# Ternary rounding of three weight matrices: three VectorE passes per matrix in place of four

**Profiler page.** How to read it: one execution, slowest core, us unless ns; L and a number is a source line. 1 busy time by engine, 2 the same in 40 slices (tenths; PEclk the granted TensorE clock), 3 DMA queues, 4 the chain that set the end, 5 groups by cost and what they waited for, 6 DMA issues and landing times.

```text
span 1490.0 us, 41484 instructions
## 1 busy us (share of the span) xinstructions
PE 1377.3 (92%) x16706; PEld 1151.5 (77%) x16706; DVE 953.9 (64%) x3696; ACT 739.8 (50%) x2134; POOL 385.5 (26%) x616
## 2 busy tenths in 40 slices
PE   4789999999999999999999999999999999997947
PEld 3567796978879797878979697887969788794836
DVE  5857666676666667766666766666666766654532
ACT  1265636546463645646463654646364564634421
POOL 2041405041230505033050504214050412303010
PEclk8699999999999999999999999999999999997957
DMA  9410000010000001010000001000000100000000
GB/s 283 158 55 1 31 8 31 2 37 2 14 26 8 31 2 37 2 37 3 8 31 8 31 2 37 3 8 31 9 31 1 37 2 5 3 4 2 1 5 4
DMA packets 29127, 38.44 MB, mean 26 GB/s; under 512 B 12927, under 2 KB 23081, under 8 KB 28937
## 3 DMA queue, kind: packets, MB, share of 16 engines
q1 hardware_dynamic: 28936, 35.80, 7.4%
HBM read 33.69 MB, written 2.10 MB: 24 GB/s over the span
## 4 chain that ended last, share of the span: by engine, by line
PE 77%; DVE 12%; ACT 6%; issue 4%; POOL 1%; DMA 0%; SPq 0%; POOLq 0%; DVEq 0%
PE psx L543 32%; PE psx L761 7%; PE psx L897 6%; PE psx L961 5%; PE psx L829 4%; PE psx L767 3%; PE psx L708 3%; PE psx L755 2%; PE psx L636 2%; ACT mask L1049 2%; PE psx L746 1%; PE psx L645 1%; PE psx L955 1%; DVE LC L1473 1%; PE psx L588 1%
## 5 line engine op out<-in xcount | busy, mean ns | idle before, releaser
L1070 ACT ACTIVATE LB<-LB,stat_b 128x257 f32<-128x257 f32 x256 | 128.5, 504 | 65.3 <-DVE stat_b L1377 64.4
L429 POOL TENSOR_TENSOR ve_c<-ve_c,mhalf 128x1 f32<-128x1 f32 x32 | 17.3, 541 | 529.3 <-DVE ve_c L1238 529.3
L761 PE MATMUL psx<-LB 128*128 128x257 f32 x512 | 137.6, 391 | 1.5 <-DVE XN_b L1394 0.7
L543 PE MATMUL psx<-KR,LB 128*128 128x64 f32 x1024 | 131.7, 272 | 2.9 <-DVE stat_b L1377 1.3
L543 PEld LDWEIGHTS psx<-KR,LB 128*128 128x128 f32 x1024 | 124.8, 191 | 7.7 <-DVE stat_b L1377 6.7
L1377 DVE CUSTOM_DVE_ANT_0 LB<-mask,psx 128x257 f32<-128x257 f32 x256 | 104.4, 421 | 36.2 <-PE psx L761 35.6
L897 PEld LDWEIGHTS psx<-LC 32*32 32x32 f32 x7680 | 85.6, 109 | 46.7 <-issue 28.5
L897 PE MATMUL psx<-LC 32*32 32x32 f32 x7680 | 103.9, 198 | 14.0 <-DVE LC L1510 6.7
L1029 ACT ACTIVATE LA<-psx 128x256 f32<-128x256 f32 x48 | 18.4, 384 | 177.6 <-PE psx L543 177.6
L761 PEld LDWEIGHTS psx<-LB 128*128 128x128 f32 x512 | 86.5, 189 | 19.3 <-issue 7.4
L543 PE MATMUL psx<-W1m,XNT_c 128*128 128x176 f32 x512 | 99.0, 316 | 0.0
(11 more groups left out here) (259 smaller groups left out, 3274.3 us busy)
## 6 DMA issues: line engine op xcount, KB each, us to landing
CT<-in_ctxT SPq DMA_DIRECT2D x32, 514.0 KB, 4.5
xin<-in_x SPq DMA_DIRECT2D x16, 128.0 KB, 2.1
LB<-in_W_o SPq DMA_DIRECT2D x1, 2048.0 KB, 10.6
out<-XC SPq DMA_DIRECT2D x16, 128.0 KB, 1.7
W1m<-in_W1T SPq DMA_DIRECT2D x1, 1408.0 KB, 6.8
W2m<-in_W2T SPq DMA_DIRECT2D x1, 1408.0 KB, 10.3
W3m<-in_W3T SPq DMA_DIRECT2D x1, 1408.0 KB, 13.8
segi<-in_itok SPq DMA_DIRECT2D x64, 0.5 KB, 3.6
```

The costliest lines, as they stand in the source:

```text
L543: last = mm(o, lhs(c), rhs(c), start=c == 0, stop=c == n - 1)
L761: mm(PB[:, q, 0:T], QT[:, b, (2 * pb + q) * P:(2 * pb + q + 1) * P], KT[:, b], start=True, stop=True).then_inc(s["s_ps"], 1)
L1070: act.activation(EX[k % 2][:, q], EX[k % 2][:, q], ACT.Exp, bias=stat["b"][:, m:m + 1], scale=-1.0, accum_out=stat["b"][:, m + 2:m + 3]).t ...
```

**Old kernel.**

- time, median of 3 runs (lowest, highest): 1490.72 us (1488.52, 1491.47)
- the profiled execution: its own time / its span: 1491.79 us / 1490.0 us
- TensorE matmul busy, whole span: 1377.3 us, 92%
- VectorE / ScalarE / GpSimd busy, whole span: 953.9 / 739.8 / 385.5 us
- chain of waits that ended last, whole span: PE 77%, DVE 12%, ACT 6%
- VectorE busy, 40 to 60 us: 17.35 of 20 us
- TensorE busy and granted clock, 40 to 60 us: 11.89 of 20 us, 0.50
- TensorE busy and granted clock, 64 to 68 us: 4.00 of 4 us, 1.00

**Reference program.**

```python
def ternary_quant(w):
    s = jnp.mean(jnp.abs(w))
    q = jnp.clip(jnp.round(w / s), -1.0, 1.0) * s
    return w + jax.lax.stop_gradient(q - w)
w1q = ternary_quant(w1)
w3q = ternary_quant(w3)
w2q = ternary_quant(w2)
h1 = jnp.einsum('bsd,hd->bsh', x, w1q)
h3 = jnp.einsum('bsd,hd->bsh', x, w3q)
g = jax.nn.silu(h1) * h3
return jnp.einsum('bsh,dh->bsd', g, w2q)
```

**Change tried.** The two indicator passes now each compare and multiply by s, with two per-partition scalars in one tensor_scalar: `below` = (w < -s/2)·s and `above` = (w > s/2)·s. The third pass writes `above - below` straight into the matrix. The two passes that made the sign and the difference from w, and the one that added that difference to w, are gone. The first pass is no longer waited for by itself. The buffers, the places of the calls and what waits for them are the same.

```diff
                 m = mats[k]
                 above, below = quant
-                then(dve.tensor_scalar(below, m, scales[:, 6 + k:7 + k], None, ALU.is_lt))
-                then(dve.scalar_tensor_tensor(above, m, scales[:, 3 + k:4 + k], below, ALU.is_gt, SUB))
-                then(dve.scalar_tensor_tensor(above, above, scales[:, k:k + 1], m, MUL, SUB))
-                dve.tensor_tensor(m, m, above, ADD).then_inc(s["ternary"], 1)
+                dve.tensor_scalar(below, m, scales[:, 6 + k:7 + k], scales[:, k:k + 1], ALU.is_lt, MUL)
+                then(dve.tensor_scalar(above, m, scales[:, 3 + k:4 + k], scales[:, k:k + 1], ALU.is_gt, MUL))
+                dve.tensor_tensor(m, above, below, SUB).then_inc(s["ternary"], 1)
                 dve.wait_ge(s["ternary"], k + 1)
```

**After the run.** The kernel needs nearly the same time, 0.16% less.

| | before | after |
|---|---|---|
| median of 20 runs (lowest, highest) | 1491.41 us (1487.92, 1493.22) | 1488.12 us (1486.16, 1492.38) |
| ratio after / before | | 0.9984, 95% interval 0.9978 to 0.9991 |
| profiled execution: span | 1490.0 us | 1485.4 us |

The kernel became faster by 0.16%: 0.0016 · 1491 = 2.4 us, with an interval of 1.3 to 3.3 us. The two medians in the table lie 3.3 us apart, a ratio of 0.9978, which is the edge of that interval; the size of the gain is known no better than this.

What follows compares the result with a forecast made beforehand. TensorE sets the time overall, but the change acts in the first 65 us, where VectorE is busy 17.35 of 20 us. Path gains of 1.2, 0.3 and 1.0 us sum to 2.5 us, giving 1488.2 us, range 1485.4 to 1490.4.

Steps and rivals of the forecast that it cites:

- The price of the new passes: In each rounding on VectorE: two new passes at 1.05 us each, a rounding 3.9 us instead of 6.41 us.
- even two passes of 1.82 us: If two-scalar passes took 1818 ns, each call would save 1.0 us and the path still 2.3 us.
- The first two terms: Row maxima start at 42.22 instead of 43.40 us after call one, 1.2 us; scaling after call two, 0.3 us.
- The third term: After call three, gating starts when tanh ends, 61.43 instead of 62.86 us; TensorE is busy until 62.80: 1.0 us.
- That the gain reaches the end: Behind the roundings nothing has slack; the prologue's gain arrives almost whole, and the 16 tiles do the same work.
- The way to a slower kernel: Earlier weight loads and shifted first tile meet lanes worse, 0.2 us per tile on 16: 1491.5 us or more; slower: 0.04.

Runs made afterwards that it cites:

- a second trace: The changed kernel run once more, unaltered, against its own first trace: preparation stretch 44.30 us (first 44.42 us), up matmuls 7.62 us (7.75 us).

**Why the prediction was right, and where one step was too large.**

**Main cause.** The new rounding saves 2.5 us of VectorE time in each of three calls, 7.5 us, and the kernel became 2.4 us faster (ratio 0.9984, 0.9978 to 0.9991). The gain is that small because each call ran beside a chain of TensorE and ScalarE work that held up the next step until only 1.1, 0.3 and about 1 us before the call did. As soon as a call is shorter than that, the next step waits for the other engines. The trace of the changed kernel has three new waits of VectorE, 1.6, 2.4 and 1.7 us. Three runs show it directly: 1.76 us more per rounding made the kernel before 4.2 us slower (2.8 to 5.7); the same pass left the changed one where it was (0.9980, 0.9972 to 0.9989, of the kernel before); and leaving the rounding out altogether gave nothing further (0.9986, 0.9977 to 0.9995). The earlier loads of the last block's weights are excluded as a cause by the kernel without rounding, which issues them 3.3 us earlier still and gains nothing from it.

**The price of the new passes.** The prediction took 1.05 us for a two-scalar pass over 1536 elements, scaled from a row of 410 ns for 256 elements, which had two scalars, to one of 1012 ns for 1536, which had one. With two it took 1.07 us, and the old passes with two tensors and a scalar had taken 1.82 us. The prediction also held that even two passes of 1.82 us would have cost the path little; 1.76 us more per rounding, which cost the changed kernel nothing that its time shows and 0.2 us in the trace, bears that out. The Trainium skill, in VectorE: DVE Perf Modes, section "Mode 2×_2P — use both read ports for one tensor", says that an f32 tensor_scalar in SBUF doubles its rate through the second read port, and that an operation with two tensors cannot. The trace agrees for what an element adds: from 256 to 1536 elements a pass with one tensor and two scalars goes from 410 to 1073 ns, 0.52 ns for each, and one with two tensors from 420 to 1758 ns, 1.05 ns for each.

**The first two terms.** The prediction let each next step start when its TensorE input ends, and so took 1.2 us as the gain behind the first call and 0.3 us behind the second. The traces have 1.08 and 0.25 us, and a run with these two calls alone in the new form has the same.

**The third term was mis-sized.** The prediction took the whole break of 0.99 us that TensorE had in front of the last 16 of the 48 matmuls of the up projections, waiting for VectorE behind the third call, as gain. The break did go, but the stretch of the matmuls went from 8.24 us only to 7.75 us, a gain of 0.5 us (0.6 us in a second trace, 7.62 us). The failed step was to hold the matmuls' own time constant. TensorE's granted clock is 0.50, its 1.2 GHz level, in the roundings' stretch, and returns to 1.00, 2.4 GHz, during the up projections: 2.9 us after their start before, 4.5 us after it in the changed kernel. The lower level lasted 23.9 us in both, while the work in it had been pulled forward, so that more of the up matmuls ran at 1.2 GHz. With the third call alone in the new form, where nothing ahead of the up projections had moved, the clock rose 3.1 us after their start, the matmuls took 7.10 us, and the preparation stretch, from the first weight sum to the first tile's feed-forward residual, shrank by 1.13 us. With the first two calls alone in the new form the clock rose 4.7 us after the start, and the first 32 up matmuls took 6.1 us where they had taken 5.2 us; the wait behind the old third call hid that. The parts, 1.33 us for the first two calls and 1.13 us for the third, sum to 2.46 us, close to the 2.5 us of the prediction; together they gave 1.83 us (1.95 us in the second trace), and the missing 0.5 to 0.6 us is what the matmuls took longer. The last block's weights, which load beside the up matmuls in the changed kernel, do not explain it: at the upper level TensorE did 25 matmuls in 2.60 us with the DMA engines busy for 0.84 of the time, and before 20 in 2.20 us with none.

The rows for it, granted clock in the column before the last two, of the kernel before and of the changed one (us; busy of PE, PEld, DVE, ACT, POOL; clock; DMA share; GB/s):

```profile
36.70:60.40 23.70, 14.31 (x61) 9.18 (x62) 20.98 (x25) 6.63 (x22) 1.76 (x2) 0.50 0.33 99
60.60:62.80 2.20, 2.20 (x20) 2.00 (x18) 2.17 (x2) 0.38 (x1) 0.00 (x0) 1.00 0.00 0
```

```profile
35.50:59.20 23.70, 15.96 (x69) 10.83 (x70) 15.43 (x23) 6.70 (x21) 1.82 (x2) 0.50 0.45 117
59.40:62.00 2.60, 2.60 (x25) 2.60 (x25) 2.53 (x12) 0.38 (x1) 0.00 (x0) 1.00 0.84 297
```

In 23.7 us at the lower level TensorE did 69 matmul instructions instead of 61, and VectorE 15.43 us of work instead of 20.98 us. The Trainium skill, in TensorE: Matmul & The Clock Gate, section "What's actually happening", says that the throttled state is the default and that activity releases it; the trace agrees in so far as the clock fell to 0.50 while TensorE stood idle (no matmul between 34.1 and 35.9 us in the changed kernel, with the fall at 35.3 us) and rose in the up projections, the first long run of matmuls behind it.

**That the gain reaches the end.** The prediction let the shift of the preparation arrive whole. At the first tile's feed-forward residual the changed kernel is 3.34 us ahead, 1.51 us of them from before the first changed instruction; at the same point of the 16th tile it is 3.83 us ahead. The way to a slower kernel, a worse meeting of the lanes kept in all tiles at 0.2 us each, did not occur. What lies between the 1.8 to 1.95 us of the traces and the 2.4 us of the times is inside the interval of 1.3 to 3.3 us, and is not explained further.

**Where luck helped.** The forecast of 1488.2 us came within 0.1 us of the median of 1488.12 us, closer than its working earned. It started from 1490.72 us, where 20 runs of the kernel before have their median at 1491.41 us, and its gain of 2.5 us held a term that was 0.5 us too large. That it lies so near the 2.4 us of the ratio is chance: the interval is 2 us wide, and the traces show less.

**What to carry to other kernels.**

A pass that ends just after its rival on another engine is worth only the distance between the two ends, however much of it is cut: read for each place where it sits which input of the next step comes second last, and take that distance, not the engine time saved. The same slack is then free for other work: three passes of 1.76 us on VectorE cost the changed kernel nothing that its time shows. And an operation with one tensor and two per-partition scalars costs VectorE less than one with two tensors and a scalar: 1.07 against 1.82 us for 128 x 1536 in f32.

**What was not expected of the hardware.**

The lower granted clock around the roundings lasted 23.9 us in seven of eight traces, from the kernel with no rounding passes to the one before with 19.2 us of them, and 27.3 us in the eighth, which had 24.5 us. It ended as many microseconds after its beginning in a kernel that had its matmuls earlier, which took back 0.5 to 0.6 us of a gain of 2.5 us. Why it lasts that long was not tried.

The 15 tiles from the first feed-forward residual to the last took 1264.4 us before and 1263.9, 1265.4, 1266.8, 1266.6, 1264.9 and 1265.8 us in six other traces (changed, changed again, changed with one more pass, without rounding, with the third call alone in the new form, before with one more pass), with the same instructions in the same order there. These differences, of up to 2.9 us, are as large as the whole gain, and so are those of the start of the first weight sum, 27.36 to 29.76 us: one trace beside one other could not have shown a gain of 2.4 us in the span, and the distances inside the preparation could.
